# Two stages of a graph kernel at once: hypergraph loop in single PE steps on two PSUM banks, and an attention stage without its empty place

### What is the reference?

```python
x = _layernorm(x + L0(x, H, adj, ...))   # hypergraph attention
x = _layernorm(x + L1(x, adj, ...))      # graph attention, 8 heads of 128, then an output layer
x = _layernorm(x + L2(x, adj, ...))      # three message steps
x = _layernorm(x + L3(x, ..., adj))      # node adaptive convolution

# L0, per batch: 64 hyperedges, softmax over nodes, gated mix, softmax over edges, graph mean
h = x @ W
agg = einsum('ben,bnf->bef', alpha, h)
beta = sigmoid((h @ a_gn)[:, None, :] + (agg @ a_ge)[:, :, None])
all_he = elu(beta[..., None] * h[:, None] + (1.0 - beta[..., None]) * agg[:, :, None])
industry = einsum('nm,bmf->bnf', adj / deg, x @ W_ind)
g = einsum('bne,benf->bnf', softmax(fence + se), all_he)
pair = stack([industry, g], axis=2)
out = einsum('bnk,bnkf->bnf', softmax(tanh(pair @ fcW + fcb) @ av), pair)

# L1: one gat_layer for each head and one for the output
def gat_layer(x, graph, W, b):
    h = x @ W
    s = einsum('bnd,bmd->bnm', h, h) * graph
    a = softmax(where(s == 0.0, NEG_INF, s), axis=2)
    return einsum('bnm,bmd->bnd', a, h) + b
```

### Which lines change?

Hypergraph stage: the 16 graph-mean matmuls are spread one to a turn over 16 turns and use two banks, `ps_b` for the first half and `ps_a` for the second; the second half now runs in turns 36 to 47. The closing part's `hidden`, `difference` and `turn_back` steps are spread to other turns in single matmuls or halves, the last steps of the setup move four turns later, and `logits` and `h_rows` get buffers of their own. Attention stage: output 5 moves from the middle of batch 6 behind head 7 of batch 7, so that outputs 5, 6 and 7 follow it without an empty place. The folded sums `h_fold` have three buffers for two, the norm works in `x_rows` in place of `y`, and the last head's sums are issued some tiles earlier.

```diff
-        logits = z_pair[:, 0:2, :].rearrange("p a n -> p (a n)")
-        h_rows = z_pair[:, 2:4, :].rearrange("p a (t n) -> p (a t) n", n=P)
+        logits = sb("h_logits", [P, N])
+        h_rows = sb("h_h_rows", [P, NT, P])
+        def convolved(h):
+            return (ps_b, ps_a)[h]
...
-                    if i == 46 or i == 48:
-                        h = (i - 46) // 2
+                    if i == 50 or i == 52:
+                        h = (i - 50) // 2
...
-                CONVOLVED = {0: 1, 2: 1, 3: 2, 4: 1, 6: 1, 7: 2, 11: 2, 12: 1, 14: 1, 15: 2, 16: 1, 18: 1}
+                CONVOLVED = (0, 1, 2, 5, 6, 7, 9, 10, 36, 38, 40, 42, 44, 45, 46, 47)
                 def convolve_at(p, i):
-                    first = sum(n for at, n in CONVOLVED.items() if at < i)
-                    for step in range(first, first + CONVOLVED.get(i, 0)):
-                        h, t = divmod(step, NT)
+                    if i in CONVOLVED:
+                        h, t = divmod(CONVOLVED.index(i), NT)
...
-                        mm = nc.tensor.matmul(ps_b[:, :], ind_rows[:, t, :], adjT[:, t, half_cols(h)], start=(t == 0), stop=(t == NT - 1))
+                        mm = nc.tensor.matmul(convolved(h)[:, :], ind_rows[:, t, :], adjT[:, t, half_cols(h)], start=(t == 0), stop=(t == NT - 1))
...
-                DIFFERENCES = {30: (0, 0, 1), 31: (0, 1, 2), 32: (0, 3, 1), 44: (1, 0, 1), 45: (1, 1, 2), 46: (1, 3, 1)}
+                HIDDEN = (13, 15, 17, 19, 29, 31, 33, 35)
+                DIFFERENCES = (21, 23, 24, 25, 37, 39, 41, 43)
+                TURNED_BACK = (48, 49, 53, 55)
...
-                    if 22 <= i <= 28 and i % 2 == 0:
+                    if i in HIDDEN:
...
-                    if i == 51:
-                        pe.wait_ge(e["h_blended"], 2 * (r + 1))
-                        turn_back(r, 0)
-                    if i == 55:
-                        pe.wait_ge(e["h_y_ready"], 2 * r + 1)
-                        turn_back(r, 1)
+                    if i in TURNED_BACK:
+                        h, part = divmod(TURNED_BACK.index(i), 2)
+                        if part == 0:
+                            pe.wait_ge(*((e["h_y_ready"], 2 * r + 1) if h else (e["h_blended"], 2 * (r + 1))))
+                        turn_back(r, h, 2 * part, 2)
...
-        h_fold = [sb(f"g_h_fold{k}", [P, HN]) for k in range(2)]
+        h_fold = [sb(f"g_h_fold{k}", [P, HN]) for k in range(3)]
...
-        sq = sb("g_sq", [P, 4, 2, C])
+        sq = h_rows
...
-                if h == 3 and 1 <= b < BATCH - 1:
+                if h == 3 and 1 <= b < BATCH - 2:
                     units.append((b - 1, "out"))
+        units.append((BATCH - 3, "out"))
         units.append((BATCH - 2, "out"))
-        units.append(None)
         units.append((BATCH - 1, "out"))
...
-                        if i == 1 and is_head(u - 2):
+                        if i == (0 if at_once(u - 2) else 1) and is_head(u - 2):
                             fall(u - 2, 0)
                             fall(u - 2, 1)
...
-                        if i == 3 and later(u - 3):
+                        if i == (1 if at_once(u - 2) else 3) and later(u - 3):
                             gather(u - 3)
-                        if i == 3 and at_once(u - 2):
+                        if i == 1 and at_once(u - 2):
                             gather(u - 2)
```

More of the change, by code:

```diff
@@ L306, in post_at @@
                         nc.gpsimd.tensor_tensor(outT[:, :], gT[:, :], indT[r % 2][:, :], ALU.subtract).then_inc(e["h_gap_ready"], 1)
-                    if i == 54 and r < LAST:
+                    if i == 55 and r < LAST:
                         pool.wait_ge(e["h_mean_ready"], r + 1)
                         nc.gpsimd.tensor_tensor(y, y, mean[:, :].unsqueeze(2).broadcast_to([P, 2 * NT, C]), ALU.subtract).then_inc(e["h_centred"], 1)
-                    if i == 60:
+                    if i == 61:
                         pool.wait_ge(e["h_var_ready"], r + 1)
@@ L314, in post_at @@
                         nc.gpsimd.tensor_tensor(rstd[:, :], var[:, :], minus_half[:, :], ALU.pow).then_inc(e["h_rstd_ready"], 1)
-                    if i == 61 and r < LAST:
+                    if i == 62 and r < LAST:
                         pool.wait_ge(e["h_rstd_ready"], r + 1)
@@ L436, in setup_at @@
                         mm.then_inc(e["h_cT_ready"], 1)
-                    if i == 50:
+                    if i == 54:
                         pe.wait_ge(e["h_gatee_ready"], s + 1)
@@ L467, in degrees @@
                     mm.then_inc(e["h_deg_ready"], 1)
-                CONVOLVED = {0: 1, 2: 1, 3: 2, 4: 1, 6: 1, 7: 2, 11: 2, 12: 1, 14: 1, 15: 2, 16: 1, 18: 1}
+                CONVOLVED = (0, 1, 2, 5, 6, 7, 9, 10, 36, 38, 40, 42, 44, 45, 46, 47)
                 def convolve_at(p, i):
-                    first = sum(n for at, n in CONVOLVED.items() if at < i)
-                    for step in range(first, first + CONVOLVED.get(i, 0)):
-                        h, t = divmod(step, NT)
-                        if step == 0:
+                    if i in CONVOLVED:
+                        h, t = divmod(CONVOLVED.index(i), NT)
+                        if h == 0 and t == 0:
                             pe.wait_ge(e["h_irows_copied"], 2 * (p + 1))
@@ L479, in convolve_at @@
                                 pe.wait_ge(e["h_y_ready"], 2 * (p - 1))
-                        if step == NT:
-                            pe.wait_ge(e["h_ind_copied"], 2 * p + 1)
-                        mm = nc.tensor.matmul(ps_b[:, :], ind_rows[:, t, :], adjT[:, t, half_cols(h)], start=(t == 0), stop=(t == NT - 1))
+                        if h == 1 and t == 0 and p < LAST:
+                            pe.wait_ge(e["h_hT_copied"], 2 * (p + 2))
+                        mm = nc.tensor.matmul(convolved(h)[:, :], ind_rows[:, t, :], adjT[:, t, half_cols(h)], start=(t == 0), stop=(t == NT - 1))
                         if t == NT - 1:
@@ L497, in difference, with turn_back @@
                         mm.then_inc(e["h_d_ready"], 1)
-                def turn_back(r, h):
-                    for t in range(NT // 2):
+                def turn_back(r, h, first, count):
+                    for t in range(first, first + count):
                         at = (h * NT // 2 + t) * P
@@ new lines, in turn_back @@
+                    if first + count == NT // 2:
+                        mm.then_inc(e["h_oT_ready"], 1)
+                HIDDEN = (13, 15, 17, 19, 29, 31, 33, 35)
+                DIFFERENCES = (21, 23, 24, 25, 37, 39, 41, 43)
+                TURNED_BACK = (48, 49, 53, 55)
+                def post_at(r, i):
+                    if i in HIDDEN:
+                        n = HIDDEN.index(i)
+                        h, j = divmod(n, 4)
+                        if n == 0:
+                            pe.wait_ge(e["h_ind_copied"], 2 * (r + 1) + 1)
+                            pe.wait_ge(e["h_g_ready"], r + 1)
+                        elif n == 4:
+                            pe.wait_ge(e["h_blended"], 2 * r + 1)
+                        else:
+                            pe.wait_ge(e["h_zp_tanh"], 8 * r + n)
+                        hidden(r, h, j)
+                    if i in DIFFERENCES:
+                        h, j = divmod(DIFFERENCES.index(i), 4)
+                        if j == 0:
+                            pe.wait_ge(e["h_zp_tanh"], 8 * r + 4 * (h + 1))
+                        difference(r, h, j, 1)
+                    if i in TURNED_BACK:
[3 more added lines that the diff above has]
+                        turn_back(r, h, 2 * part, 2)
@@ L609, in _ @@
                 for h in range(2):
-                    turn_back(LAST, h)
+                    turn_back(LAST, h, 0, NT // 2)
             @block.scalar
@@ L674, in setup_at @@
                         nc.scalar.activation(coef_rows, coef_rows, ACT.Exp).then_inc(e["h_c_exp"], 1)
-                    if i == 46 or i == 48:
-                        h = (i - 46) // 2
+                    if i == 50 or i == 52:
+                        h = (i - 50) // 2
                         act.wait_ge(e["h_cT_ready"], 2 * s + h + 1)
                         nc.scalar.activation(coef[s % 2][:, half_cols(h)], own_bank(s, h)[:, :], ACT.Copy).then_inc(e["h_c_copied"], 1)
-                    if i == 50 or i == 52:
-                        h = (i - 50) // 2
+                    if i == 54 or i == 56:
+                        h = (i - 54) // 2
                         act.wait_ge(e["h_gate_ready"], 2 * s + h + 1)
@@ L703, in square @@
                     nc.scalar.activation(sq, y, ACT.Square).then_inc(e["h_square"], 1)
+                HIDDEN = (13, 15, 17, 19, 29, 31, 33, 35)
                 def post_at(r, i):
[L707 to L713, removed]
+                    if i in HIDDEN:
+                        n = HIDDEN.index(i)
+                        hidden_tanh(r, n // 4, n % 4, n)
+                    if i == 25 or i == 43:
+                        share_tanh(r, (i - 25) // 18)
```

(53 more changed lines are left out.)

41 lines of the change are left out of this document (14 added, 27 removed).

### Where does the old version spend its time?

How to read it: one execution, slowest core, us unless ns; L and a number is a source line. 1 busy time by engine, 2 the same in 40 slices (tenths; PEclk the granted TensorE clock), 3 DMA queues, 4 the chain that set the end, 5 groups by cost and what they waited for, 6 DMA issues and landing times. The chain is left out here.

```text
span 3096.2 us, 66367 instructions
## 1 busy us (share of the span) xinstructions
PE 2672.9 (86%) x27587; PEld 1201.2 (39%) x27587; DVE 2413.5 (78%) x2730; ACT 2002.8 (65%) x2747; POOL 2011.7 (65%) x1476
## 2 busy tenths in 40 slices
PE   5878878878659999999999999999999759599997
PEld 3212222211124444444444444444444347374443
DVE  5798988989749898999889998999989411331998
ACT  3788887878637887888878878788888411220110
POOL 0688888888737778878778787887878523300000
PEclk7989999999879999999999999999999879699999
DMA  4000000000040020020200202002010130400000
GB/s 133 8 1 8 1 11 4 8 8 8 14 106 2 2 30 8 2 40 2 39 2 2 39 2 39 2 2 39 2 22 2 22 92 1 117 8 1 4 11 14
DMA packets 178949, 66.35 MB, mean 21 GB/s; under 512 B 165074, under 2 KB 174546, under 8 KB 178642
## 3 DMA queue, kind: packets, MB, share of 16 engines
q1 hardware_dynamic: 177058, 61.83, 9.9%
q10 hardware_dynamic: 1584, 0.20, 0.0%
HBM read 47.33 MB, written 14.68 MB: 20 GB/s over the span
## 5 line engine op out<-in xcount | busy, mean ns | idle before, releaser
L1528 DVE CUSTOM_DVE_ANT_0 g_tile<-g_ps_s,g_fence 128x1024 f32<-128x1024 f32 x576 | 705.3, 1225 | 164.1 <-PE g_ps_s L1162 95.4
L1540 DVE STREAM_TRANSPOSE g_turned<-g_tile 128x1024 f32<-128x1024 f32 x576 | 714.4, 1240 | 2.0 <-POOL g_tile L1465 1.5
L1319 ACT ACTIVATE g_tile<-g_tile,g_least 128x1024 f32<-128x1024 f32 x576 | 658.8, 1145 | 74.1 <-DVE g_least L1528 74.1
L1465 POOL TENSOR_TENSOR g_tile<-g_tile,g_row_inv 128x1024 f32<-128x1024 f32 x360 | 682.9, 1897 | 28.2
L333 POOL TENSOR_TENSOR h_weighted<-h_elu,h_coef 128x1024 f32<-128x1024 f32 x256 | 605.8, 2373 | 114.5 <-DVE h_elu L942 102.9
L1162 PE MATMUL g_ps_s<-g_x_fold,g_query 64*128 64x512 f32 x2048 | 567.7, 639 | 11.3 <-DVE g_least L1528 10.2
L1194 PE MATMUL g_ps_m<-g_turned,g_x_value 32*64 32x256 f32 x16384 | 525.1, 383 | 22.0 <-issue 18.1
L1459 POOL TENSOR_TENSOR g_row_inv<-g_row_sum,g_minus_one 128x1 f32<-128x1 f32 x576 | 322.1, 560 | 285.7 <-ACT g_tile L1319 284.0
L1194 PEld LDWEIGHTS g_ps_m<-g_turned,g_x_value 32*64 32x64 f32 x16384 | 343.5, 131 | 305.9 <-issue 264.0
L546 PE MATMUL h_ps_c<-h_hT,h_pick 64*64 64x512 f32 x2048 | 290.3, 638 | 148.7 <-DVE h_shifted L917 148.4
L917 DVE SCALAR_TENSOR_TENSOR h_shifted<-h_ps_c,h_agg,h_beta 128x1024 f32<-128x1024 f32 x256 | 327.4, 1279 | 53.6 <-PE h_ps_c L546 45.5
(11 more groups left out here) (343 smaller groups left out, 3118.7 us busy)
## 6 DMA issues: line engine op xcount, KB each, us to landing
g_x_value<-x SPq DMA_DIRECT2D x32, 256.0 KB, 6.2
g_h_value<-g_hidden SPq DMA_DIRECT2D x32, 256.0 KB, 5.8
h_weighted<-in_adj SPq DMA_DIRECT2D x8, 512.0 KB, 10.2
adjT<-h_adjT SPq DMA_DIRECT2D x8, 512.0 KB, 5.8
g_graph<-in_adj SPq DMA_DIRECT2D x8, 512.0 KB, 7.7
c_adjT<-adjT SPq DMA_DIRECT2D x1, 4096.0 KB, 14.0
k_adjT<-adjT SPq DMA_DIRECT2D x1, 4096.0 KB, 16.2
h_x_rows<-in_x SPq DMA_DIRECT2D x10, 256.0 KB, 3.8
```

Of the source, the lines that this page charges most:

```text
L1319: nc.scalar.activation(tile[k][:, :], tile[k][:, :], ACT.Exp, bias=least[k][:, :], scale=-1.0, accum_out=row_sum[k][:, :]).then_inc(e["g_p ...
L1465: nc.gpsimd.tensor_tensor(tile[k][:, :], tile[k][:, :], row_inv[k][:, :].broadcast_to([P, N]), ALU.mult).then_inc(e["g_scaled_pool"], 1)
L1528: nc.vector.tensor_tensor_reduce(out=tile[k][:, :], in0=ps_s[n % 2][:, :], in1=fence[:, i, :], scale=1.0, scalar=-LOWEST, op0=ALU.add, op1 ...
L1540: nc.vector.transpose(turned[index(u) % 2][:, :, i, :], tile[n % SLOTS][:, :].rearrange("p (m n) -> p m n", n=ROWS)).then_inc(e["g_turned" ...
```

### How long did it take before?

| what | value |
|---|---|
| time, median of 3 | 3097.53 us (3097.07 to 3100.36) |
| the profiled execution | 3097.98 us, span 3096.2 us |
| busy share of the span | PE 86%, VectorE (DVE) 78%, ScalarE (ACT) 65%, GpSimd (POOL) 65% |
| hypergraph turns | first shift 85.4 us, last shift 831.3 us (256 turns) |
| 110 to 780 us of these, VectorE busy | 169.44 of 190, 159.63 of 180, 163.42 of 182, 104.63 of 118 us |
| L546 spread, L557 add, each a group of 8 matmuls | 1.09 us and 1.06 us |
| L482, one matmul of the graph mean | median 592 ns |
| attention, VectorE per tile | L1528 1225 ns and L1540 1240 ns, x576 each |
| attention, last output stored from | 2485.5 us |
| g_h_value load, to landing | 5.8 us |

### Faster or slower?

New time over old: 0.9936, so faster.

| | before | changed |
|---|---|---|
| median, 6 runs each | 3101.39 us (3097.07 to 3107.03) | 3084.06 us (3081.62 to 3087.0) |
| ratio, 95% interval | 1 | 0.9936 (0.9925 to 0.9946) |
| the profiled execution, its span | 3097.98 us, 3096.2 us | 3085.74 us, 3084.0 us |

The account below looks back on a forecast made before the run. VectorE was taken to set the pace in both stages, the change acting where it stands still: 3097.5 us less 13 us (hypergraph loop) and 13 us (attention stage) gives 3071.5 us, range 3056 to 3086 us.

Parts of the forecast that it names:

- Single steps remove the doubles.: Hypergraph loop: single matmuls per turn replace an addition plus double graph-mean matmuls, a turn that ends in a 0.89 us wait.
- Odd turns now share with an addition and come late by an estimated 0.3 us.: Hypergraph loop: many new single matmuls share odd turns with an addition; each may come 0.3 us late, 21 in a pair.
- About 6 us are left where about 11 us are waited now: Hypergraph loop, VectorE's waits per pair: 4 us less in each of three later parts, 1 us in the first, 13 us.
- A filled place is worth 20 us.: Attention stage: the hole between VectorE's last mask at 2412.3 us and the next at 2434.16 us is filled, gaining 20 us.
- The sum of batch 7's heads takes back 3 us.: Attention stage: this sum must be ready while PE, in order, also feeds output 6; estimated cost 3 us.
- The values of output 7 come late, 4 us.: Attention stage: their 5.8 us load can start only after output 6 is mixed, just ahead of the last mix; cost 4 us.
- two prices: Attention stage: deductions from the filled place's 20 us, 3 us for batch 7's sum and 4 us for output 7's values.
- The slower case: Odd-turn steps hold up spreads 0.6 us, costing 25 us more; filled place all lost; 3110 us; chance of slower 0.03.

### Why the forecast of 3071.5 us had the right direction and was 12.6 us short

The measured kernel is 0.64% (0.54% to 0.75%) faster than before. A turn of the hypergraph loop runs from one shift of VectorE to the next; before each shift PE must have spread a row, and in every odd turn PE also adds up weighted tiles. The main cause: VectorE sets the pace of both stages, and the change took idle time from it in both, about 9 us in the hypergraph loop and about 8 us in the attention stage (with one changed function alone the kernel was 0.30% (0.19% to 0.40%) and 0.25% (0.14% to 0.36%) faster), and both gross gains are much larger than what is left of them.

Of the 12.6 us, 3.9 us are the start: the forecast subtracted from 3097.5 us, the median of three runs, and six runs have 3101.39 us. The rest is the gain: 17 us by the medians for the forecast 26 us. In the traces it is 10.3 us for 13 us in the hypergraph loop and 4.9 us for 13 us at the end of the attention stage.

**"Single steps remove the doubles."** Right: in the first 16 turns of the four pairs, where the double graph-mean matmuls stood, the loop is 15.9 us shorter, more than the whole net gain of that stage. But half of the graph mean also left these turns for turns 36 to 47, and no run tells the two apart.

**"Odd turns now share with an addition and come late by an estimated 0.3 us."** Right in kind, too small in size; this is the mis-sized term of the hypergraph sum. An odd turn with the addition (1.06 us) and one `hidden` or `difference` matmul (1.12 us) takes 3.07 us from shift to shift, an even turn 2.49 us: 0.58 us more, and VectorE's wait there is 0.64 us. Before, the `hidden` and half of the `difference` matmuls stood alone on even turns and cost 0.15 us at most (2.65 us for 2.50 us); the other differences stood two together in two odd turns of 3.77 us. Turns 16 to 48 of the three later pairs became 12.0 us longer. All four pairs together: 15.9 us less, 8.9 us more, 3.3 us less, net 10.3 us; 13 us had been forecast. That the odd turns are the cause of most of this is shown: with those matmuls moved to even turns, together with the ScalarE and VectorE steps that follow them, the kernel took 3074.59 us for 3084.06 us, the three pairs' turns 16 to 48 gave back 9.1 of the 12.0 us, and VectorE's waits for the spread from 110 to 780 us fell from 39.7 us to 21.5 us. The other 2.9 us, in the two pairs that have the next pair's setup beside them, stay open.

The reason is a window. PE's spread writes the bank that VectorE's shift reads, and starts when the shift has ended; it must be back within the 1.22 us of VectorE's other step. A matmul issued after the addition still runs when the shift ends (700.16 to 701.28 us in one such turn, the shift's end at 700.58 us), and PE starts the spread only behind it. The Trainium skill asks for this fence ("PSUM — Partial Sum Buffer", section "PSUM bank collisions raise a hardware error": "Semaphore-guard PSUM by bank × quadrant"); in the trace it is PE's wait for the shift, 0.35 to 1.83 us in the turns of the last pair that are not late.

**"About 6 us are left where about 11 us are waited now" in a pair.** This is the step that failed in size, and the stage's total hides it. The forecast took its 13 us out of VectorE's waits for late spreads and turned-back halves together. The waits for late spreads did not shrink at all: from the first to the last shift they were 45.5 us in 49 waits and became 47.7 us in 71, about 12 us in a pair. What disappeared are the waits for the turned-back halves, 9.8 us, and four waits of the shift for ScalarE's exponential, 4.7 us; the first had no price of its own in the forecast, the second was not in it. That the stage still gained 10.3 us is in part luck. Which edit of the stage removed these two kinds of wait was not run alone.

**"A filled place is worth 20 us."** Right: the first mask of the last output comes 2.5 us after the last one before it, where it was 23.1 us, 20.5 us gained.

**"The sum of batch 7's heads takes back 3 us."** It took back twice as much: the unit of output 6 lasts 24.5 us from its first to its last mask, where it was 18.6 us, 5.9 us. The chain for the sum, from PE's first share to its first use, took 7.4 us when everything else was idle (2417.72 to 2425.12 us before) and 9.5 us now (2391.03 to 2400.55 us): ScalarE waited 3.42 us to copy the last share, as GpSimd, still normalising a tile, had not yet read the share before it, and PE stood 4.08 us. With a buffer of its own and the additions first, that wait was 1.47 us and the unit 2.5 us shorter; it did not get shorter by more because VectorE then waited 2.56 us for a tile that GpSimd normalised behind the additions. In the changed kernel three gaps between masks make up the 5.9 us: each was 2.53 us in the kernel before, and they are 7.01, 3.30 and 3.22 us now. The long one is the sum; for the two short ones VectorE waits 0.91 and 0.83 us for PE, which also projects and sums two heads there.

**"The values of output 7 come late, 4 us."** Right in kind and nearly in size: the stretch from the last mask to the copy of the last output grew by 6.1 us. The load itself is 3.1 us of them (shown by loading into a free buffer: 28.4 us became 25.4 us). The other 3.0 us were not in the forecast: without the empty place, output 6's rows are made after the last mask and in front of the last mix (read from the trace, not tried by a run). The Trainium skill's advice in "DMA: Bandwidth & Descriptors", section "Rules for kernel authors", to issue a DMA early and wait for it late, could not be followed with one value buffer: the trace has the load issued at 2435.19 us, when the mix of output 6 freed the buffer, and PE idle for 3.88 us on it.

**Missed altogether: the norm of output 6.** The forecast had two prices; there was a third. With outputs 6 and 7 back to back, VectorE took output 6's variance behind output 7's leaky step, and GpSimd ended the one norm before it began the other: 17.2 us for 13.5 us at the end of the stage. Swapping the two VectorE instructions gave all 3.6 us back.

So the attention terms are 20.5 - 5.9 - 6.1 - 3.6 = 4.9 us in the traces, for 13 us in the forecast. The timed runs put it at 4 to 11 us; that the middle of the timing lies at 8 us stays open within its interval. Between the traces the stage also differs by stretches at a lower granted clock (0.92 and 0.93 in the two units from 1375.77 to 1422.13 us, 1.00 in the same units before), which cost the profiled execution about 2 us, and the two units behind them another 1.3 us. They are no effect of the change: in the traces of the kernels with one changed stage they fall elsewhere.

**The slower case** (odd turns at 0.6 us, all of the filled place lost, 3110 us) was near in one of its two conditions: the odd turns do cost 0.6 us. It failed on what this would do to the sum: it put 25 us against a gain of 13 us, where the first turns alone gained 15.9 us and the pairs' ends another 3.3 us. And it failed on the filled place, of which a quarter remained.

### What carries over to other kernels?

Where one engine's turn has a window for another, cost each extra piece of work by the window of the turn that it falls in (here a 1.12 us step cost at most 0.15 us without an addition beside it, 0.58 us with one) and not by its length; spreading doubles helps only if the singles land in turns that have room. A filled pipeline slot gives its whole length (20.5 us here), but everything that lived in the slack around it, a sum, a single buffer, the order of two instructions at the end, has to be listed and priced in turn: together they took 15.6 us. And a total near its forecast does not show that the terms were right: compare each kind of wait before and after.

### What did the runs show of the hardware that was not expected?

An execution's time has pieces that move with the granted clock. In the turns of the hypergraph loop from 170 to 200 us it was 0.83 in the trace of before and 1.00 in that of the changed kernel. The changed loop's turns 16 to 48 of pair 0 took 89.7 us in three traces at 1.00 there, and 91.4 to 91.8 us in three others at 0.89 to 0.94. With a clock of 0.92 a unit of the attention stage took 21.8 us where it took 20.7 us at 1.00. Reading a local effect between two fixed points of a trace, at the same clock, gave the same number in seven of the eight kernels (the 19.1 us of the last output's masks; with the sum of the heads brought forward it was 18.3 us). The whole time could not resolve effects of 3 us: with the late values moved, 3.1 us shorter in the trace, the median was 3083.57 us beside 3084.06 us.
